# Expert layer's head: the second pair's rows taken behind upward chunks, the second block's weights split after the attention, its token rows taken within the first block

### What is the reference?

```python
def _L1_ffn_ref(x, gate_w, w_gate, w_up, w_down):
    B, S, D = x.shape                      # 4, 1024, 256
    E = gate_w.shape[0]                    # 8 experts, hidden size 1024
    k = S // E * CAPACITY                  # 256 tokens for each expert and batch
    logits = jnp.einsum('bsd,ed->bse', x, gate_w)
    affinity = jax.nn.softmax(logits, axis=-1)
    affinity = jnp.transpose(affinity, (0, 2, 1))
    gating, idx = jax.lax.top_k(affinity, k)
    x_in = x[bidx, idx]
    h = jax.nn.silu(jnp.einsum('bekd,eid->beki', x_in, w_gate)) * jnp.einsum('bekd,eid->beki', x_in, w_up)
    x_e = jnp.einsum('beki,edi->bekd', h, w_down)
    out = jnp.zeros_like(x).at[bidx, idx].add(gating[..., None] * x_e)
    return out
...
x = x + jnp.tanh(g_xattn[1]) * _L1_xattn_ref(_layernorm(x, axis=-1), ctx_768, ...)
x = x + jnp.tanh(g_ffn[1]) * _L1_ffn_ref(_layernorm(x, axis=-1), ...)
```

### Which lines change?

The up weights' eight pieces are split in the order 0, 2, 4, 6, 1, 3, 5, 7, and `up` waits for the first four before chunk 0 and for the rest before chunk 4. Block 1's pieces are split by ACT and DVE right after the attention, around and after the second softmax. The second pair's rows go through PE and ACT behind chunks 1 to 4 of block 0, with the gates' copy and the first count at chunk 7. Block 1's transposes stand behind chunk 3 of block 0, its high half at ACT's chunk 5 and its low half at DVE's chunk 6. `rows_high` starts after one half of the transposes. The last block writes its four results into four PSUM banks and releases them one by one. The gates' store of the second pair moves behind the loads of block 1.

```diff
+        UP_PIECES = (0, 2, 4, 6, 1, 3, 5, 7)
...
-                cols = slice(f * UC, (f + 1) * UC)
+                cols = slice(UP_PIECES[f] * UC, (UP_PIECES[f] + 1) * UC)
...
+        def result(j, n):
+            if j == NB1 - 1:
+                return (psYb[:, 0, :], psYb[:, 2, :], psXb[:, 0, 0:D], psXb[:, 1, 0:D])[n]
+            return psYb[:, n, :]
...
         def topk_sync(sp):
...
             load_down(sp, 0)
-            gates_sync(sp, 1)
+
+        def second_high(act, f):
+            if f == 0:
+                act.wait_ge(d_w[0], 32)
+            cols = slice(UP_PIECES[f] * UC, (UP_PIECES[f] + 1) * UC)
+            act.activation(W1uh[1][:, cols], w1u[:, cols], ACT.Copy, scale=SW).then_inc(d_wh, 1)
 
         def topk_scalar(act):
+            for f in range(FT1 // 2):
+                second_high(act, f)
             soft_exp(act, 1)
             copies_act(act, 1)
-            for n in range(ROWS):
-                rows_act(act, 1, n, psYb[:, n, :].rearrange("p (k n) -> p k n", k=2))
-            gates_act(act, 1)
-
-        def topk_tensor(pe):
-            for n in range(ROWS):
-                rows_pe(pe, 1, n, [psYb[:, n, k * P:(k + 1) * P] for k in range(2)])
+            for f in range(FT1 // 2, FT1):
+                second_high(act, f)
...
             soft_div(dve, second, 1)
-            count(dve, second, 1, 0)
+            for f in range(FT1):
+                cols = slice(UP_PIECES[f] * UC, (UP_PIECES[f] + 1) * UC)
+                dve.wait_ge(d_wh, FT1 + f + 1)
+                dve.scalar_tensor_tensor(W1ul[1][:, cols], w1u[:, cols], SW, W1uh[1][:, cols],
+                                         ALU.mult, ALU.subtract).then_inc(d_wl, 1)
...
                 load_down(sp, j)
+                if j == 1:
+                    gates_sync(sp, 1)
...
+            def next_transposes(j, ph):
+                if j != 1:
+                    transposes(j, ph)
...
-                last.then_inc(d_xt, 1)
+                    last.then_inc(d_xt, 1)
...
                 pe.wait_ge(d_xl, KD * j + KD)
-                pe.wait_ge(d_wl, FT1 * j + FT1)
                 for f in range(FT1):
+                    if f % (FT1 // 2) == 0:
+                        pe.wait_ge(d_wl, FT1 * j + FT1 // 2 + f)
...
                     last.then_inc(d_g, 1)
+                    if j == 0 and 1 <= f < 1 + ROWS:
+                        rows_pe(pe, 1, f - 1, [psYb[:, f - 1, k * P:(k + 1) * P] for k in range(2)])
+                    if j == 0 and f == 3:
+                        transposes(1, 1)
...
-                    if n % 2 == 0:
+                    if j == NB1 - 1:
+                        pe.wait_ge(d_yo, NT * (j - 1) + 2 * min(n, 1) + 2)
+                    elif n % 2 == 0:
...
-                    if n % 2 == 1:
+                    if n % 2 == 1 or j == NB1 - 1:
                         last.then_inc(d_y, 1)
...
-            pipeline(pe, NB1, DD, [(2, up), (1, transposes), (3, down)], unroll=4, straight=True)
+            pipeline(pe, NB1, DD, [(2, up), (1, next_transposes), (3, down)], unroll=4, straight=True)
...
             def rows_high(j, ph):
                 par = ph % 2
-                act.wait_ge(d_xt, j + 1)
                 wait(act, d_g, FT1 * (j - 1))
                 for k in range(KD):
+                    act.wait_ge(d_xt, KD * j + (k + 1))
                     act.activation(gxh[:, par, k, :], psXb[:, k, :], ACT.Copy, scale=SX).then_inc(d_xh, 1)
...
+            def first_step(f):
+                def run(j, ph):
+                    n = {2: 0, 3: 1, 4: 2, 6: 3}.get(f)
+                    if j == 0 and n is not None:
+                        rows_act(act, 1, n, psYb[:, n, :].rearrange("p (k n) -> p k n", k=2))
+                    if j == 0 and f == 5:
+                        rows_high(1, 1)
+                    if j == 0 and f == 7:
+                        gates_act(act, 1)
+                return run
...
+            def first_step(f):
+                def run(j, ph):
+                    if j == 0 and f == 6:
+                        rows_low(1, 1)
+                    if j == 0 and f == 7:
+                        count(dve, ch, 1, 0)
+                return run
```

More of the change, by code:

```diff
@@ L2162, in down @@
                         at = f * D
-                        last = mm3(pe, psYb[:, n, :], hh1[:, par, f, rows], hl1[:, par, f, rows], W1dh[:, par, at:at + D],
+                        last = mm3(pe, result(j, n), hh1[:, par, f, rows], hl1[:, par, f, rows], W1dh[:, par, at:at + D],
                                    W1dl[:, par, at:at + D], f == 0, f == FT1 - 1)
-                    if n % 2 == 1:
+                    if n % 2 == 1 or j == NB1 - 1:
                         last.then_inc(d_y, 1)
@@ L2178, in run @@
                     par = ph % 2
-                    if isinstance(j, int) and j == 0:
+                    if j < 2:
                         return
@@ L2217, in results @@
                 for n in range(NT):
-                    if n % 2 == 0:
+                    if j == NB1 - 1:
+                        act.wait_ge(d_y, 2 * j + n + 1)
+                    elif n % 2 == 0:
                         act.wait_ge(d_y, 2 * j + (n // 2 + 1))
-                    act.activation(yo1[:, par, n, :], psYb[:, n, :], ACT.Copy, scale=gsc[:, ph, n:n + 1]).then_inc(d_yo, 1)
+                    act.activation(yo1[:, par, n, :], result(j, n), ACT.Copy, scale=gsc[:, ph, n:n + 1]).then_inc(d_yo, 1)
             def hidden_high(f):
@@ L2229, in hidden_high, with next_rows @@
                 return run
+            def first_step(f):
[8 more added lines that the diff above has]
+                return run
+            def next_rows(j, ph):
+                if j != 1:
+                    rows_high(j, ph)
             work = [(2, silu(0)), (1, up_high(0)), (2, down_high(0))]
             for f in range(1, FT1):
-                work += [(2, silu(f)), (2, hidden_high(f - 1)), (1, up_high(f)), (2, down_high(f))]
-            work += [(2, hidden_high(FT1 - 1)), (1, rows_high)]
+                work += [(2, silu(f)), (2, hidden_high(f - 1)), (1, up_high(f)), (2, down_high(f)), (2, first_step(f))]
+            work += [(2, hidden_high(FT1 - 1)), (1, next_rows)]
             pipeline(act, NB1, DD, work + [(3, results)], unroll=4, straight=True)
@@ L2297, in one_hot, with next_rows @@
                 return run
+            def first_step(f):
[5 more added lines that the diff above has]
+                return run
+            def next_rows(j, ph):
+                if j != 1:
+                    rows_low(j, ph)
             work = [(2, hidden(0)), (1, up_low(0)), (2, down_low(0))]
             for f in range(1, FT1):
-                work += [(2, hidden(f)), (2, hidden_low(f - 1)), (1, up_low(f)), (2, down_low(f)), (2, choose(2, f"f{f - 1}")), (2, one_hot(f - 1))]
-            work += [(2, hidden_low(FT1 - 1)), (1, rows_low), (3, choose(3, "n1")), (3, choose(3, "n2")), (3, choose(3, "n3"))]
+                work += [(2, hidden(f)), (2, hidden_low(f - 1)), (1, up_low(f)), (2, down_low(f)), (2, choose(2, f"f{f - 1}")), (2, one_hot(f - 1)), (2, first_step(f))]
+            work += [(2, hidden_low(FT1 - 1)), (1, next_rows), (3, choose(3, "n1")), (3, choose(3, "n2")), (3, choose(3, "n3"))]
             pipeline(dve, NB1, DD, work, unroll=4, straight=True)
@@ L2327, in _ @@
                 attn1_tensor(pe)
-                topk_tensor(pe)
                 ffn1_tensor(pe)
```

### What did one profiled run look like?

How to read it: one execution, slowest core, us unless ns; L and a number is a source line. 1 busy time by engine, 2 the same in 40 slices (tenths; PEclk the granted TensorE clock), 3 DMA queues, 4 the chain that set the end, 5 groups by cost and what they waited for, 6 DMA issues and landing times.

```text
span 1406.2 us, 29217 instructions
## 1 busy us (share of the span) xinstructions
PE 1297.4 (92%) x9858; PEld 975.7 (69%) x9859; DVE 911.0 (65%) x2128; ACT 761.5 (54%) x2315; POOL 627.0 (45%) x664
## 2 busy tenths in 40 slices
PE   7966699999999999899999985899999999999997
PEld 3755588879999968788888773356656666566555
DVE  2887664565555577778776885777776555566651
ACT  3775332432332365988887752655645555555551
POOL 2177678666666540454444433133333333333113
PEclk8675599999999999999999996999999999999999
DMA  4657444654334351100210103244444444444322
GB/s 146 213 163 184 96 50 56 122 109 67 63 60 64 63 142 40 39 32 32 91 39 24 34 31 93 106 120 121 121 121 124 150 158 148 126 130 129 108 45 31
DMA packets 81546, 133.17 MB, mean 95 GB/s; under 512 B 24662, under 2 KB 71260, under 8 KB 76316
## 3 DMA queue, kind: packets, MB, share of 16 engines
q1 hardware_dynamic: 51132, 93.92, 20.1%
q0 software_dynamic: 29312, 37.57, 16.5%
q10 hardware_dynamic: 992, 0.27, 0.1%
HBM read 95.08 MB, written 36.65 MB: 94 GB/s over the span
## 4 chain that ended last, share of the span: by engine, by line
PE 70%; DVE 10%; DMA 6%; issue 5%; POOL 5%; ACT 2%; SPq 0%; POOLq 0%; ACTq 0%; DVEq 0%
PE psG L124 5%; PE psG L126 5%; PE psG L125 5%; PE psU L124 5%; PE psU L126 5%; PE psU L125 5%; PE psYb L124 4%; PE psYb L125 4%; PE psYb L126 4%; DMA stage<-in_w 3%; PE psP L1798 2%; PE psS L124 2%; PE psS L125 2%; PE psS L126 2%; PE psOL L126 2%
## 5 line engine op out<-in xcount | busy, mean ns | idle before, releaser
L2118 POOL DMA_INDIRECT out_x<-yo,gidx x64 | 100.2, 1566 | 324.0 <-ACT yo L2220 310.8
L2268 DVE SCALAR_TENSOR_TENSOR hid<-psU,sil 128x512 f32<-128x512 f32 x128 | 88.4, 691 | 167.2 <-ACT sil L2209 166.7
L980 POOL DMA_INDIRECT x_rows<-yo,tabs x78 | 124.7, 1599 | 91.7 <-ACT yo L1052 68.0
L1720 ACT ACTIVATE pr<-psS,mx 128x77 f32<-128x77 f32 x512 | 158.8, 359 | 5.2 <-DVE mx L1889 5.2
L2209 ACT ACTIVATE sil<-psG 128x512 f32<-128x512 f32 x128 | 76.4, 597 | 118.1 <-PE psU L126 118.1
L126 PE MATMUL psYb<-W1dh,hl 128*128 128x256 f16 x512 | 139.6, 273 | 0.0
L125 PE MATMUL psYb<-W1dl,hh 128*128 128x256 f16 x512 | 139.6, 273 | 0.0
L124 PE MATMUL psYb<-W1dh,hh 128*128 128x256 f16 x512 | 139.6, 273 | 0.0
L1079 DVE SCALAR_TENSOR_TENSOR hid<-psU,sil 128x512 f32<-128x512 f32 x78 | 53.8, 690 | 127.3 <-ACT sil L1043 127.2
L1720 ACT ACTIVATION_READ_ACCUMULATOR pr<-psS,mx 128x1 f32 x512 | 123.6, 242 | 0.0
L1043 ACT ACTIVATE sil<-psG 128x512 f32<-128x512 f32 x78 | 46.5, 596 | 134.2 <-PE psU L126 132.2
(11 more groups left out here) (407 smaller groups left out, 4331.1 us busy)
## 6 DMA issues: line engine op xcount, KB each, us to landing
w1u<-in_w SPq DMA_DIRECT2D x16, 2048.0 KB, 7.4
w1d<-in_w SPq DMA_DIRECT2D x16, 1024.0 KB, 9.7
stage<-in_w SPq DMA_DIRECT2D x8, 1536.0 KB, 8.9
X<-in_x SPq DMA_DIRECT2D x8, 512.0 KB, 8.6
n_rows<-xc SPq DMA_DIRECT2D x8, 512.0 KB, 9.0
x_rows<-X SPq DMA_DIRECT2D x8, 512.0 KB, 10.2
X<-x_rows SPq DMA_DIRECT2D x8, 512.0 KB, 8.0
out_x<-X SPq DMA_DIRECT2D x32, 128.0 KB, 1.7
```

Source lines behind the costliest of these rows:

```text
L980: pool.indirect_dma_start(x1_rows[:, :], bass.IndirectOffsetOnAxis(tabs[:, j, n, 0:1], 0), yo[:, par, n, :], None, compute_op=ALU.add).the ...
L1720: ins = act.activation(pr1[:, par, h * LK:(h + 1) * LK], psS1[:, q, i * LK:(i + 1) * LK], ACT.Exp, bias=mx1[:, h:h + 1], scale=1.0 / (SX * ...
L2118: pool.indirect_dma_start(out_rows[:, :], bass.IndirectOffsetOnAxis(gidx[:, half, col:col + 1], 0), yo1[:, j % 2, n, :], None, compute_op= ...
L2268: dve.scalar_tensor_tensor(hid1[:, f % 2, :], psU1[f % 2][:], SH / (SX * SW), sil1[:, f % 2, :], ALU.mult, ALU.mult).then_inc(d_hid, 1)
```

### How long did it take before?

| what | before |
|---|---|
| time, median of 3 (lowest to highest) | 1408.33 us (1406.64 to 1409.36) |
| the profiled execution: its own time, span of its trace | 1407.95 us, 1406.2 us |
| PE / DVE / ACT / POOL busy share of the span | 92% / 65% / 54% / 45% |
| 845 to 850 us: PE busy, granted PE clock | 0.00 us, 0.79 |
| 855 to 870 us (end of selection, head of block 0): PE busy, granted PE clock | 7.59 us of 15, 0.50 |
| 890 to 895 us (block 0 to block 1): PE busy, granted PE clock | 2.01 us of 5, 1.00 |
| 895 to 900 us: PE busy, granted PE clock | 4.12 us of 5, 0.66 |
| 900 to 910 us: PE busy, granted PE clock | 8.98 us of 10, 1.00 |
| 910 to 920 us: PE busy, granted PE clock | 10.00 us of 10, 1.00 |

### What was expected?

PE bounds the expert blocks at 2.6 us a chunk; 3.9 idle, 1.8 clock and 0.7 head, less about 1 and about 1, make 4.4, with chunk 3's wait 4.7: 1408.3 less 4.7 is 1403.6 us, between 1400.3 and 1406.6.

### Did it help?

Run time stayed within half a per cent, down by 0.33%.

| what | before | after |
|---|---|---|
| time, median (lowest to highest, runs) | 1408.6 us (1406.64 to 1413.2, 20) | 1403.88 us (1399.95 to 1410.7, 20) |
| ratio to before, 95% interval | | 0.9967 (0.9955 to 0.9979) |
| profiled execution: own time, span | 1407.95, 1406.2 us | 1399.95, 1398.2 us |
| PE / DVE / ACT / POOL busy share | 92% / 65% / 54% / 45% | 93% / 65% / 54% / 45% |

The kernel became faster by 0.33%, that is 4.6 us of 1408.6. The two traces differ by more, 8.0 us, but 2.3 us of that arose ahead of the change: the instruction that forms the row indices `gidx`, the last thing block 0's gather needs, starts at 856.80 us before and at 854.51 after, and the code up to there does the same work.

A forecast was written before the change was run, and what follows sets the result against it.

The forecast's parts named there:

- The stop between the blocks: Between blocks 0 and 1: 3.9 us of PE idle won, less about 1 for transposes and about 1 waiting on DVE.
- The clock: Block 1's first chunk ran partly at half clock, 4.4 us to its silu where a chunk takes 2.6; 1.8 us won.
- The weights' load: Block 1's down weights: load takes 5.0 us alone, 10.62 behind 2 MB; chunk 3 waits 0.7 us instead of 1.02.
- The head of block 0: Before block 0: the gather ended the wait; only handing over after half of 1.96 us of transposes wins, about 0.7 us.
- The end: After the last block: nothing won; POOL's four additions run back to back from 1392.93, released by the former block's DMA.

### Why was the prediction right, and where not?

Forecast were 1403.6 us, 4.7 us won; measured were 1403.88 us, ratio 0.9967 (0.9955 to 0.9979). The main cause is that PE no longer stops between the expert layer's blocks 0 and 1, and does not stop for the down weights behind it either: its idle time between the blocks fell from 3.88 to 0.96 us, the chunk after it, which no longer meets a lowered clock, takes 2.80 us instead of 4.38, and block 1's chunk 3 waits 0.31 us instead of 1.02. With block 1's token rows alone put back behind block 0, PE stopped for 4.79 us, that chunk took 5.27 us, and the kernel was no longer measurably faster than before (ratio 0.999, 0.9974 to 1.0006).

Point by point:

- **The stop between the blocks.** Forecast: 3.9 us idle regained, less 1 us for the second pair's transposes within block 0 and 1 us in which DVE's low half of the rows still comes late, so 1.9 us. Measured in the traces: block 0's first matmul to block 1's went from 27.12 to 25.19 us, 1.93 us (2.04 from block 0's first silu on). Taken one by one: the wait for the low half was 0.96 us, and putting the second pair's rows back in front of block 0 shortened the stretch from block 0's first silu to block 1 by 0.85 us.
- **The clock.** Forecast 1.8 us for the chunk behind the stop, measured 1.58 (4.38 to 2.80): the forecast set in 2.6 us, the spacing of two chunks, where a block's first chunk takes 2.80 to its silu at the full clock. The granted clock was 0.66 in the 5 us from the end of the stop before, and 1.00 in the two stretches of 5 us around the border after. After stops of 3.88, 4.79, 6.47 and 6.91 us the next chunk ran at a lowered clock, after those of 0.96, 1.02 and 1.77 us it did not. The Trainium skill, "TensorE: Matmul & The Clock Gate", section "HAM oscillation — how this bites in real kernels", says that where PE waits long for data between two tiles of work it is throttled again, and the next tile starts cold, that is at the lower clock; the traces agree, with the stops and the clock just given.
- **The weights' load.** Forecast: 5 us instead of 10.6 from issue to landing, and a wait of 0.7 us in block 1's chunk 3. Measured: 5.1 us, and a wait of 0.31 for the 1.02 of before, so 0.71 us. The forecast named this as a detail of 0.3 us, but the rest hangs on it. The chain of waits before shows it: it runs over the load and not over the stop, so that chunk 3 could not have started earlier with the stop closed alone (830 to 910 us; start us, us, engine, tile, line):

```profile
893.72 0.33 SPq L1629
894.10 10.62 DMA w1d<-in_w
...
905.06 0.59 ACT sil L2209
905.67 0.70 DVE hid L2268
...
906.42 0.39 PE psG L124
```

With the 2 MB load of block 2's up weights alone put back ahead of it, chunk 3 waited 6.47 us and the stretch from block 0's first silu to its first result grew from 48.41 to 56.88 us; with the whole splitting put back into block 0 the kernel was slightly slower than before (ratio 1.0015, 1.0001 to 1.0028). Before the change the late load cost PE only the 1.02 us, because block 1 was itself late. In the traces early rows without the early load are a loss: from the row indices to block 0's first result they took 72.78 us with the load alone put back and 75.15 with the splitting, 68.98 before. The Trainium skill, "DMA: Bandwidth & Descriptors", section "Bandwidth", gives 6.15 us of transfer for 1 MB by another path (issued from GpSimd); here 1 MB issued from SP landed within 4.9 to 5.2 us where no other weights were in flight, and the measurement decides.
- **The head of block 0.** Forecast 0.7 us from handing over half of the transposes; measured 0.67: from the transposes to block 0's first matmul it is 4.02 us before and 3.35 after. A part was lost ahead of it, since the transposes, which wait for the gather, began 8.21 us behind the row indices and not 7.94; so 0.40 us is left between the two traces, and 0.51 to 0.57 in the five other kernels that have it (11.39 to 11.45 us against 11.96). The step was right; why the gather came later is not shown.
- **The end: here a step failed.** The forecast said that nothing is won there, since POOL's last four additions run back to back, released by the former block's DMA. That DMA landed late in the trace of before (POOL idle 3.46 us for it, 2.43 to 2.58 in the six other traces; why is not shown), so that the first two additions ended just when the last results came, and both bounds met. The third addition's own row in that trace did name ACT's `yo` as its releaser, and the forecast stopped at the first addition's row:

```profile
1396.62 1.54 POOL L2118 DMA_INDIRECT out_x<-yo,gidx  x1 [0.30 <-ACT yo L2220]
```

With results released in pairs again the third addition stood 1.14 us for ACT, 0.84 more than the usual 0.30, and from PE's last results to the end it took 10.28 us instead of 9.31. So about 0.8 to 1.1 us is won at the end when the DMA lands early; the run times (ratio 0.9978 with pairs, 0.9967 without) are too wide to settle the size.

Summed by the two traces, the head and the blocks give 4.62 us (68.98 to 64.36 us from the row indices to block 0's first result) and the end 1.07, together 5.7 us, where the runs show 4.6 with an interval of 3.0 to 6.3. From the first result to the last both kernels take the same, 470.0 us, so nothing was given back later. How close the forecast total came is partly luck: the weights' load gave 0.4 us more than forecast and the head and the clock 0.5 less, and the missed 1 us at the end lies within the interval.

### What carries over to other kernels?

A stop at a border of blocks is often held from two sides: take the wait that shows away, and then ask which load or buffer was late behind its cover; here the early weights without the early rows won nothing measurable (ratio 0.999), nor did the early rows without the early weights (1.0015). Side work put into the block where PE is the bound costs its full PE time, 0.85 us here; put where PE waited for a gather anyway, it did not make the block start later (11.45 us after the row indices against 11.56). To judge the end of a kernel read every row of the tail with its releaser, not only the first, since a late transfer in one trace can hide another bound of the same length.

### What did the runs show of the hardware that was not expected?

- The last step that every kernel here shares ahead of the change, the row indices, was ready at times from 853.13 to 859.31 us in seven traces. That spread of 6.2 us is larger than the whole gain. The four traces from one chip lie within 0.43 us (858.88 to 859.31), so whether the rest comes from the chip or from the execution stays open; two traces are to be compared from a common event, and the gain itself taken from many runs.
- PE's granted clock rose at different moments of block 0's first chunk: with the same twelve matmuls it took from 4.28 to 5.34 us to its silu in seven traces. At 5.34 us the whole chunk ran at the lower of the two levels. Eight more transposes just ahead of the block do not decide it: of the two kernels that have them there, the kernel before took 4.28 us and the other 5.34. What does is not shown.
